# Graph attention on 4096 nodes: adjacency tiles loaded in four parts, scanned after other projections

### What does this kernel compute?

```python
adj = jnp.maximum(adj, jnp.eye(n))
keys    = jnp.einsum('nj,hjk->hnk', x, Wks)      # 8 heads of 64
queries = jnp.einsum('nj,hjk->hnk', x, Wqs)
values  = jnp.einsum('nj,hjk->hnk', x, Wvs)
atts = jnp.einsum('hqk,hmk->hqm', queries, keys) / 8
atts = softmax(atts - 1e16 * (1 - adj)[None])
x = layernorm(x + jnp.einsum('hqm,hmk,hko->qo', atts, values, Wo))
```

### What was edited?

An adjacency tile, 128 rows of 4096 numbers, is loaded by four transfers of 1024 columns each in place of one, and whoever reads it waits for all four. Tiles 0 to 15 are scanned after projections 1, 2, 3, 4, 6, 7, 8, 9, 11, 12, 13, 14, 16, 17, 18, 19 (before: 1, 2, 3, 5, 6, 7, 9, 10, 11, 13, 14, 15, 17, 18, 19, 21), and tiles 16 to 19 after 21, 23, 25, 27 (before: 22, 24, 27, 29).

```diff
+    PARTS = 4
@@
         def scans(n):
-            return [t for t in range(EARLY) if n == (1 + 4 * t // 3 if t < GT else 22 + 5 * (t - GT) // 2)]
+            return [t for t in range(EARLY) if n == (1 + 5 * t // 4 if t < GT else 21 + 2 * (t - GT))]
@@
             def load_adj(t):
                 if LAST_USE[t] >= 0:
                     sp.wait_ge(adj_used, LAST_USE[t] + 1)
-                sp.dma_start(adj_buffer(t), adj_t[t, :, :]).then_inc(adj_in[BUFFER[t]], 16)
+                for part in range(PARTS):
+                    m = slice(part * N // PARTS, (part + 1) * N // PARTS)
+                    sp.dma_start(adj_buffer(t)[:, m], adj_t[t, :, m]).then_inc(adj_in[BUFFER[t]], 16)
@@
             def itself(t):
-                dve.wait_ge(adj_in[BUFFER[t]], USES[t] * 16)
+                dve.wait_ge(adj_in[BUFFER[t]], USES[t] * PARTS * 16)
```

### What did one profiled run look like?

One profiled execution on the slowest core, in us unless ns is written; L12 is line 12 of the kernel. 1 busy time (PEld: TensorE's weight loads), 2 busy tenths in 40 slices (PEclk: granted clock), 3 DMA queues, 4 the chain that ended last, 5 costly groups with the idle time before them and its releaser, 6 DMA issues. The chain is left out here.

```text
span 528.8 us, 5328 instructions
## 1 busy us (share of the span) xinstructions
PE 409.0 (77%) x1582; PEld 235.3 (44%) x1582; DVE 316.5 (60%) x801; ACT 164.3 (31%) x481; POOL 236.4 (45%) x226
## 2 busy tenths in 40 slices
PE   5995849994997999979868807857797895279980
PEld 2432313442443444336546506645574672267660
DVE  1116002424116007796989999799897874999940
ACT  2221112321231332013414403414555352133770
POOL 2000000000001730777427777787777877787220
PEclk9999879997998999979979967978999797669996
DMA  9999999999999752699999510887668785667100
GB/s 316 427 424 424 426 426 393 433 422 420 393 404 412 250 209 120 219 396 428 414 388 381 174 61 15 261 275 236 231 224 291 255 275 199 214 200 237 56 31 22
DMA packets 41295, 150.45 MB, mean 285 GB/s; under 512 B 13406, under 2 KB 18526, under 8 KB 37168
## 3 DMA queue, kind: packets, MB, share of 16 engines
q0 software_dynamic: 20640, 59.90, 33.7%
q1 hardware_dynamic: 11552, 69.34, 32.1%
q10 hardware_dynamic: 9072, 20.84, 10.1%
HBM read 137.64 MB, written 21.25 MB: 300 GB/s over the span
## 5 line engine op out<-in xcount | busy, mean ns | idle before, releaser
L466 POOL DMA_INDIRECT arena<-kv_table,near x114 | 127.0, 1114 | 48.6 <-issue 34.5
L542 PE MATMUL bank<-w,xT 128*128 128x512 f32 x256 | 125.4, 637 | 1.7 <-DMA w<-in_L_gnn_Wks_dram 1.7
L595 PE MATMUL bank<-ident,arena 128*128 128x128 f32 x456 | 64.9, 301 | 59.1 <-DVE arena L1039 58.9
L430 POOL DMA_INDIRECT order_table<-rec,rank x32 | 32.5, 1015 | 173.1 <-DVE rank L945 163.9
L864 DVE MAX8 keys<-bank 128x8 int32<-128x128 f32 x128 | 28.4, 283 | 118.7 <-PE bank L521 118.7
L595 PEld LDWEIGHTS bank<-ident,arena 128*128 128x128 f32 x456 | 58.4, 156 | 66.8 <-issue 62.8
L993 DVE TENSOR_TENSOR row<-arena,bank 128x1024 f32<-128x1024 f32 (+5 forms) x34 | 65.8, 1935 | 23.0 <-DMA arena<-kv_table,near 16.0
L542 PEld LDWEIGHTS bank<-w,xT 128*128 128x128 f32 x256 | 50.3, 207 | 54.9 <-issue 54.4
L580 PE MATMUL bank<-w,xT 128*128 128x512 f32 x128 | 66.6, 646 | 3.1 <-DVE lg L1024 2.1
L1039 DVE TENSOR_TENSOR arena<-arena,pr 128x1536 f32<-128x1536 f32 (+2 forms) x48 | 66.9, 1422 | 1.1
L996 DVE TENSOR_REDUCE lg<-row 128x16 f32<-128x1024 f32 (+5 forms) x34 | 66.0, 1941 | 1.2
(11 more groups left out here) (87 smaller groups left out, 331.5 us busy)
## 6 DMA issues: line engine op xcount, KB each, us to landing
arena<-in_adj_dram SPq DMA_DIRECT2D x32, 2048.0 KB, 17.5
kv_table<-row ACTq DMA_DIRECT2D x32, 512.0 KB, 11.3
row_x<-in_x_dram ACTq DMA_DIRECT2D x31, 128.0 KB, 14.0
arena<-kv_table,near POOLq DMA_INDIRECT x114, 5.6
w<-in_L_gnn_Wks_dram SPq DMA_DIRECT2D x2, 256.0 KB, 4.2
w<-in_L_gnn_Wvs_dram SPq DMA_DIRECT2D x2, 256.0 KB, 5.1
w<-in_L_gnn_Wqs_dram SPq DMA_DIRECT2D x2, 256.0 KB, 43.7
wo_sb<-in_L_gnn_Wo_dram SPq DMA_DIRECT2D x1, 512.0 KB, 16.5
```

The source lines that it names most:

```text
L430: nc.gpsimd.indirect_dma_start(order[:, :], bass.IndirectOffsetOnAxis(ap=rank[:, i:i + 1], axis=0), rec[:, i, :], None).then_inc(order_out ...
L466: nc.gpsimd.indirect_dma_start(gathered(t)[:, a, :], None, kv[:, :], bass.IndirectOffsetOnAxis(ap=near[:, place, 1 + a:2 + a], axis=0), bo ...
L542: last = nc.tensor.matmul(banks[KV + 2 * (n % 2) + j][:], xT[:, n % 2, c, :], w[:, c, j * HK:(j + 1) * HK], start=(c == 0), stop=(c == DC ...
L595: last = nc.tensor.matmul(banks[OT_PS[t % 2]][:, k * P:(k + 1) * P], v[:, a, HK + k * P:HK + (k + 1) * P], ident[:], start=(a == 0 and k = ...
```

### How fast was the old version?

| | before |
|---|---|
| median of 3 runs | 534.18 us (531.61 to 536.09) |
| the profiled execution, its own time | 530.61 us |
| its span | 528.8 us |
| TensorE busy | 409.0 us (77%) |
| VectorE busy | 316.5 us (60%) |
| GpSimd busy | 236.4 us (45%) |
| ScalarE busy | 164.3 us (31%) |
| DMA | 150.45 MB in 41295 packets |

### What did the forecast say?

Transfers were taken to bind the first stage up to about 170 us, then TensorE. 15 us of TensorE idle plus 2 us from the scan order gave 534 - 17 = 517 us, 500 to 533 in 8 of 10.

### Faster or slower?

Faster: a run takes 3.1% less time than it did.

The changed kernel takes 516.75 us (median of 4 runs, 514.95 to 517.27), the kernel before 532.89 us beside it (530.43 to 536.09): a ratio of 0.9688, 95% interval 0.9626 to 0.9749. The profiled execution took 517.27 us, its span is 515.5 us; before it was 530.61 and 528.8. So the two traces differ by 13.3 us, the medians by 16.1.

What follows compares the result with a forecast made beforehand.

Steps and rivals of the forecast that it cites:

- Transfers bind the first stage up to about 170 us: First stage: transfers are saturated up to about 170 us; after that TensorE is full.
- the bytes come in a poor order, some six tiles early: First stage: tiles run ahead while x and stores starve; by 160 us about 65 MB moved, only 52 MB needed.
- 15 us of TensorE's idle time come back: First stage, two stretches holding 22 us of TensorE idle: two thirds return, 15 us.
- 2 us more, as the last early scan at projection 27 lets the lists come before the last store: End of first stage: last early scan moves from projection 29 to 27; lists and four x fetches precede the last store, 2 us.
- The rest of the span moves along whole: Second stage: bytes and TensorE work stay, so it starts and ends earlier by the whole gain, 534 - 17 = 517 us.
- The same bytes, at the same rate: Transfers with rows cut to 4 KB: x and stores land several times sooner, tiles later, the same bytes.
- The prediction's way to a slower end, 542 us: First stage: tiles hold TensorE at each scan, packets cost some 5% of transfer rate over 170 us; over 1% slower: 0.09.

### Why was the prediction right, and where it was off?

The prediction said 517 us (500 to 533); measured are 516.75 us against 532.89, a ratio of 0.9688 with an interval of 0.9626 to 0.9749.

The main cause is the size of the piece in which an adjacency row moves. With 16 KB rows the tiles ran ahead, and the small transfers that TensorE needs next came late: x loads issued between 20 and 165 us landed after 20.0 us (median) and key/value stores after 18.1 us. With each tile loaded as four transfers of 1024 columns, 4 KB of a row, they landed after 7.1 and 7.3 us. TensorE's wait for x, 24.3 us, and ScalarE's for stores, 30.0 us, went to none. Cutting the tiles alone, in the scan order of before, took 517.0 us (ratio 0.9693), as much as the whole change. That it is the piece and not the number of transfers is shown by two kernels with two transfers per tile: with 2048 columns each (8 KB rows) x landed after 14.1 us, with every other block of 1024 columns each (4 KB pieces) after 7.3. For the whole time 8 KB rows were enough: 4.2 us of the wait for x and 7.7 us of that for stores were left, and the kernel took 515.1 us.

The Trainium skill has this rule on the page "DMA: Bandwidth & Descriptors", section "Queues, rings and completion order": each DMA engine goes round the queues that have work, and changes over only when a packet is done. The landing times of 20.0, 14.1 and 7.1 us for rows of 16, 8 and 4 KB agree with it. The page of the profile counts a row of a tile's transfer as one packet (4127 packets of 8 KB and more before, 4096 of them the rows of 32 tiles, and 31 after); no trace shows after how many of them an engine changes over, so the turns themselves are inferred from the landing times.

Point by point:

- *Transfers bind the first stage up to about 170 us, and the bytes come in a poor order, some six tiles early.* Right. The changed kernel moved 62.4 MB by 160 us, less than the 65.5 of before, and still had the degree ranks of the first 16 tiles, which need the scan of tile 16, out at 146.21 in place of 168.99 us.
- *15 us of TensorE's idle time come back.* Right in size, by two errors that cancel: in the first 180 us TensorE is busy 162.0 us in place of 147.0 (summed over stretches of 20 us), but the two stretches that the 15 us were read from, 40 to 80 and 120 to 160 us, gave back 18.8 us, and 5.4 us were lost from 80 to 120 us, where scans now wait for their tiles. The time for the key/value projection matmuls also fell, from 125.4 to 118.5 us in all, 637 to 607 ns each. In the kernel before, the eight of a projection took 3.60 us as a rule, and several that came behind a pause took more, up to 6.38 us at 52.20 us; the mean granted clock from 40 to 80 us was 0.83 there and 1.00 in the changed kernel.
- *2 us more, as the last early scan at projection 27 lets the lists come before the last store.* This step failed. The fetches that follow the lists did begin at 183.22 us in place of 209.99, but cutting the tiles alone, without the new order, took 517.0 us against 516.75: the order adds nothing there. With whole tiles it does what was said of it: the new order alone let the gathers begin 3.7 us sooner and took 527.5 us, 0.9% less, for the last store lands early there (issued at 208.9 us in the kernel before, 2.9 us to landing) and it was the lists that came last. With the tiles cut it is the store that comes last in either order: issued at 189.4 us in the changed kernel and at 190.6 in the old order, it landed after 6.8 and 7.2 us, as the tiles still saturate the DMA engines at the new end of the stage (busy share 1.02 from 180 to 200 us; before, 0.42 from 200 to 220 us). GpSimd sat 9.2 us for it in the changed kernel.
- *The rest of the span moves along whole.* This step failed too. The gathers began 17.9 us sooner, and the traces end 13.3 us apart. The loss goes with VectorE's waits for tiles in the second stage, 10.5 us in place of 2.9. With 8 KB rows these waits were 1.5 us, and of a lead of 17.2 us 16.3 reached the end; with two transfers of 4 KB pieces they were 15.7 us, and of 14.2 us only 6.7. From the first gather to the end it took 312.3 to 314.7 us in the four kernels with waits of 3.0 us and less (the kernel before, the new order alone, 8 KB rows, and the change with tiles 24 to 31 in one transfer each), and 317.5 to 321.2 us in the three with 10.5 and more (the change, the cut tiles alone, two transfers of 4 KB pieces), one profile each. With 8 KB rows, the change and two transfers of 4 KB pieces the waits grow as the bytes moved by 160 us fall (64.5, 62.4 and 61.1 MB): the first stage is over sooner, with fewer tiles in.
- *The same bytes, at the same rate.* Not quite: from 40 to 80 us 4 KB rows moved at 407 GB/s, 8 KB rows at 417, 16 KB rows at 426. The prediction's way to a slower end, 542 us, had tiles with a smaller share hold TensorE at its scans, and took a rate lower by 5% for time on the path over 170 us. The rate did fall, by 4.5%, and scans did hold TensorE, but for 9.4 us in all (none before), less than the 24.3 us for x alone that went. What else the lower rate cost would lie in the waits of the second stage.

That 517 was hit so closely has luck in it: the traces differ by 13.3 us and the medians by 16.1, the profiled execution of before being among its fastest, that of the change its slowest. In the traces the lead at the first gather was 17.9 us where 17 were forecast, without the 2 us of the order, and 4.6 us of it were lost again.

Loading only the late tiles, 24 to 31, which are scanned in the second stage, in one transfer each was meant to win those waits back, and did (3.0 us); but the kernel took 520.6 us, as the last store now landed after 12.8 us in place of 6.8, beside 16 KB rows, and the gathers began at 204.21 in place of 197.19. Here a share that one queue got was taken from another, and which one mattered changed with the stage. What remains open is the best piece: 8 KB rows took 515.1 us, ratio 0.9663 (0.9614 to 0.9712), not told apart from the change by its interval; and why two transfers of 4 KB pieces took 521.8 us (519.6 to 527.0), with the same landing times as four, beyond the 61.1 MB that they had moved by 160 us in place of 62.4.

### What carries over to other kernels?

Where one queue prefetches large rows and another carries small transfers that the next instruction needs, the length of the contiguous piece can decide how late the small ones come (20.0, 14.1 and 7.1 us here): try the prefetch with shorter rows, and look at the median from issue to landing of the small ones. Move a consumer's place in the program only after asking which wait ends last there, since the new scan order was worth 0.9% alone and nothing beside the cut tiles. A lead won by putting off transfers is partly owed: look in the next stage for who waits for what was put off.

### What did the runs show of the hardware?

Loading each tile by four transfers of 32 rows each, in place of four of 1024 columns over 128 rows, dropped the rate from 402 to 250 GB/s (40 to 60 us) with the DMA engines busy all the time, and the kernel took 671.75 us. The Trainium skill's page "SBUF — State Buffer", section "Door 1: The DMA port swizzle", says that a transfer's bandwidth depends on how many of 16 ports its partitions reach, and that a range of 32 reaches eight. A rate of somewhat over half agrees with that; no run here counts ports.
